# Expert layers of a routed FFN: hidden layer produced transposed, hi and lo token parts in one product, two layers alternated on TensorE

### Which function is being tuned?

```python
gate_logits = jnp.einsum('bsd,ed->bse', x, gate_w)
top_v, top_i = jax.lax.top_k(gate_logits, TOP_K)
gates = jax.nn.softmax(top_v, axis=-1)
...
for e in range(NUM_EXPERTS):
    h = jax.nn.relu(jnp.einsum('bsd,fd->bsf', x, w1[e]))    # 256 -> 1024
    y = jnp.einsum('bsf,df->bsd', h, w2[e])                 # 1024 -> 256
    out = out + combine[..., e, None] * y
```

### What was edited?

Layer 1 takes the weights as the stationary operand and the transposed tokens as the moving one, hi and lo side by side (256 columns), so that the hidden values come out with the hidden index on the partitions and need no transposing. The lo weights take 128 columns of hi tokens. The two halves of each PSUM block are added: ScalarE copies one, VectorE adds the other, ScalarE applies relu and rounds to the hi part, VectorE makes the lo part. Layer 2 takes both parts of the weights, now stored interleaved, in one product of 512 columns, and its halves are added in `gated`, ScalarE first, VectorE second. On TensorE, layer 2 of tile j and layer 1 of tile j+1 alternate in eight slices, and `rows_T(j+2)` now stands ahead of them. GpSimd's gather and scatter are as they were. The preparation of the layer 2 weights writes the interleaved layout.

```diff
+            def layer1(j, par, w, f):
+
+                dst = h_ps[f // 2][:, f % 2 * 2 * P:(f % 2 + 1) * 2 * P]
+                if f % 2 == 0 and live(j - 1, ST):
+                    wait(pe, hsum_done, (j - 1) * 4 + f // 2 + 1)
+                for c in range(DC):
+                    at = c * F + f * P
+                    w_hi, w_lo = (part[:, at:at + P] for part in w)
+                    g = gT_sb[:, par].rearrange("p (i c t) -> p c i t", i=2, c=DC)[:, c]
+                    nc.tensor.matmul(dst, w_hi, g, start=(c == 0), stop=False)
+                    last = nc.tensor.matmul(dst[:, 0:P], w_lo, g[:, 0], start=False, stop=(c == DC - 1))
+                if f % 2 == 1:
                     last.then_inc(hps_done, 1)
 
+            def layer2(j, par, w, f):
+
+                if f % 2 == 0:
+                    wait(pe, hlo_done, j * 4 + f // 2 + 1)
+                h_hi, h_lo = (hT_sb[par][:, part, f * P:(f + 1) * P] for part in range(2))
+                nc.tensor.matmul(y_ps[par][:, :], h_hi, w[:, f * 2 * D:(f + 1) * 2 * D], start=(f == 0), stop=False)
+                last = nc.tensor.matmul(y_ps[par][:, 0:D], h_lo, w[:, f * 2 * D:f * 2 * D + D], start=False, stop=(f == FC - 1))
+                if f == FC - 1:
+                    last.then_inc(yps_done, 1)
+
             def step4(j, par):
 
-                for half in range(2):
-                    wait(pe, relu_done, j * 2 + half + 1)
-                    if live(j - 1, ST):
-                        wait(pe, hlo_done, (j - 1) * 2 + half + 1)
-                    transpose(hT_ps[half], hidden_sb[:, half * 512:(half + 1) * 512], 4, hTps_done)
-                if live(j + 1, ST):
-                    layer1(j + 1, 1 - par)
                 if live(j + 2, ST):
                     rows_T(j + 2, par)
-                w = expert(j, 1)
+                w2_of = pairs_of(E + expert(j))
+                if live(j + 1, ST):
+                    w1_of = split(expert(j + 1))
+                    wait(pe, gT_done, j + 2)
                 wait(pe, y_done, j - 1)
...
+                for f in range(FC):
+                    layer2(j, par, w2_of, f)
+                    if live(j + 1, ST):
+                        layer1(j + 1, 1 - par, w1_of, f)
...
             def step4(j, par):
...
+                if live(j - 1, ST):
+                    wait(act, yps_done, j - 1)
+                for q in range(5):
+                    if q < 4:
+                        wait(act, hps_done, j * 4 + q + 1)
+                        if live(j - 1, ST):
+                            wait(act, hlo_done, (j - 1) * 4 + q + 1)
+                        nc.scalar.copy(h_sb[:, q * 2 * P:(q + 1) * 2 * P].rearrange("p (f t) -> p f t", f=2),
+                                       lead_of(q)).then_inc(hlead_done, 1)
+                    if q > 0:
+                        a, b = (q - 1) * 2 * P, q * 2 * P
+                        wait(act, hsum_done, j * 4 + q)
+                        nc.scalar.activation(hT_sb[par][:, 0, a:b], h_sb[:, a:b], ACT.Relu).then_inc(hhi_done, 1)
                 if live(j - 1, ST):
                     gated(j - 1, 1 - par)
...
             def step4(j, par):
 
...
+                for q in range(5):
+                    if q < 4:
+                        h = h_sb[:, q * 2 * P:(q + 1) * 2 * P].rearrange("p (f t) -> p f t", f=2)
+                        wait(dve, hlead_done, j * 4 + q + 1)
+                        nc.vector.tensor_tensor(h, rest_of(q), h, ALU.add).then_inc(hsum_done, 1)
+                    if q > 0:
+                        a, b = (q - 1) * 2 * P, q * 2 * P
+                        wait(dve, hhi_done, j * 4 + q)
+                        nc.vector.scalar_tensor_tensor(hT_sb[par][:, 1, a:b], h_sb[:, a:b], 0.0, hT_sb[par][:, 0, a:b],
+                                                       ALU.max, ALU.subtract).then_inc(hlo_done, 1)
+                if live(j - 1, ST):
+                    gated(j - 1, 1 - par)
                 if live(j + 2, ST):
                     rows_out(j + 2, par)
+
+            def gated(j, par):
+
+                wait(dve, ylead_done, j + 1)
+                nc.vector.scalar_tensor_tensor(y_sb[:, par], y_ps[par][:, D:], slot_gate[:, col(j)], y_sb[:, par],
+                                               ALU.mult, ALU.add).then_inc(y_done, 1)
```

More of the change, by code:

```diff
@@ L235, in lent @@
             return x_sb[:, a:a + 2 * n].rearrange("p (u n) d -> p u (n d)", u=2).bitcast(dt)
-        hT_sb, xg_sb, gT_sb, y_sb = lent(0, 2), lent(8, 1), lent(10, 1), lent(12, 1, F32)
-        hidden_sb = x_sb[:, 4:8, :].rearrange("p a b -> p (a b)")
+        hT_sb = [lent(0, 2), lent(4, 2)]
+        h_sb = work[:, 0:2].rearrange("p i a d -> p (i a d)")
+        xg_sb, gT_sb, y_sb = lent(8, 1), lent(10, 1), lent(12, 1, F32)
         row_sb = sb("row_sb", [P, 2, 1], U32)
@@ L248, in build @@
         within_ps, total_ps, slots_ps = bank[6], bank[7], bank[0]
-        h_ps, hT_ps, gT_ps, y_ps = bank[0:2], bank[2:4], bank[4][:, :].bitcast(F16), bank[5:7]
+        h_ps, gT_ps, y_ps = bank[0:4], bank[4][:, :].bitcast(F16), bank[5:7]
         total_sq = {(0, E): bank[3], (E, 2 * E - 2): bank[6], (2 * E - 2, 2 * E): bank[3]}
@@ L303, in build @@
             sem(n) for n in ("grow_done", "row_done", "gTps_done", "gT_done", "hps_done"))
-        relu_done, hTps_done = sem("relu_done"), sem("hTps_done")
-        hhi_done, hlo_done, yps_done, y_done, added, grow_first = (
-            sem(n) for n in ("hhi_done", "hlo_done", "yps_done", "y_done", "added", "grow_first"))
+        hlead_done, hsum_done = sem("hlead_done"), sem("hsum_done")
+        hhi_done, hlo_done, yps_done, ylead_done, y_done, added, grow_first = (
+            sem(n) for n in ("hhi_done", "hlo_done", "yps_done", "ylead_done", "y_done", "added", "grow_first"))
         LAG2, LAG3 = 6, 8
@@ L341, in split, with pairs_of, lead_of, rest_of @@
             return both[:, 0:UNIT], both[:, UNIT:2 * UNIT]
+        def pairs_of(k):
+            return w_sb[:, col(k)].rearrange("p a n -> p (a n)").bitcast(F16)
+        def lead_of(q):
+            return h_ps[q][:, :].rearrange("p (f i t) -> p f i t", i=2, t=P)[:, :, 0]
+        def rest_of(q):
+            return h_ps[q][:, :].rearrange("p (f i t) -> p f i t", i=2, t=P)[:, :, 1]
+        def split2(k, a, b):
+            both = pairs_of(k).rearrange("p (c i d) -> p c i d", i=2, d=D)
+            return both[:, a // D:b // D, 0], both[:, a // D:b // D, 1]
+        def raw2(k, a, b):
+            return unit(k)[:, a:b].rearrange("p (c d) -> p c d", d=D)
         HALF = UNIT // 2
@@ L602, in rows_T @@
                 transpose(gT_ps, xg_sb[:, par], 2 * DC, gTps_done, ident16[:, :])
[L604 to L615, removed]
@@ L617, in layer1 @@
-            def layer1(j, par):
-                w = expert(j, 0)
-                wait(pe, gT_done, j + 1)
-                for half in range(2):
[L622 to L627, removed]
-                    last.then_inc(hps_done, 1)
@@ L630, in step4, with expert @@
-            def step4(j, par):
-                for half in range(2):
-                    wait(pe, relu_done, j * 2 + half + 1)
-                    if live(j - 1, ST):
-                        wait(pe, hlo_done, (j - 1) * 2 + half + 1)
-                    transpose(hT_ps[half], hidden_sb[:, half * 512:(half + 1) * 512], 4, hTps_done)
-                if live(j + 1, ST):
-                    layer1(j + 1, 1 - par)
+            def expert(j):
+                return pe.value_load(exp_i[0:1, col(j)], min_val=0, max_val=E - 1)
@@ L639, in step4 @@
+            def step4(j, par):
                 if live(j + 2, ST):
                     rows_T(j + 2, par)
-                w = expert(j, 1)
+                w2_of = pairs_of(E + expert(j))
+                if live(j + 1, ST):
+                    w1_of = split(expert(j + 1))
+                    wait(pe, gT_done, j + 2)
                 wait(pe, y_done, j - 1)
[L643 to L648, removed]
@@ L649, in step4 @@
-                last.then_inc(yps_done, 1)
+                for f in range(FC):
+                    layer2(j, par, w2_of, f)
+                    if live(j + 1, ST):
+                        layer1(j + 1, 1 - par, w1_of, f)
             rows_T(0, 0)
             rows_T(1, 1)
-            layer1(0, 0)
+            w1_of = split(expert(0))
+            wait(pe, gT_done, 1)
+            for f in range(FC):
+                layer1(0, 0, w1_of, f)
             pe.wait_ge(wlo_done, SPLIT + 2)
@@ L684, in leading, with leading2 @@
                                          scale=w_scale[:, col(k)]).then_inc(whi_done, 1)
+            def leading2(k, half, count):
+                a, b = half * HALF, (half + 1) * HALF
+                plain(act, (wlo_done, count - half))
+                nc.scalar.activation(split2(k, a, b)[0], raw2(k, a, b), ACT.Copy,
+                                     scale=w_scale[:, col(k)]).then_inc(whi_done, 1)
             act.wait_ge(consts_in, 16)
@@ L792, in step3 @@
```

(26 more changed lines are left out.)

### What does the profiler show before the change?

The page is one execution under the profiler, slowest core; times in us unless marked ns, Lnnn a source line. Parts: engine busy times, 40 slices in busy tenths (PEclk is TensorE's granted clock), DMA queues, the critical chain, the costliest instruction groups (busy, mean ns, idle before and its releaser), DMA issues. The chain is left out here.

```text
span 534.0 us, 10383 instructions
## 1 busy us (share of the span) xinstructions
PE 419.9 (79%) x2568; PEld 284.7 (53%) x2569; DVE 268.3 (50%) x779; ACT 256.3 (48%) x499; POOL 229.4 (43%) x281
## 2 busy tenths in 40 slices
PE   6686456777669777761179999999999999999990
PEld 2343234554435544341137777777777777777770
DVE  2798769889817589879812222232222222232220
ACT  1576635566766667565024334444443334444430
POOL 0444628666314344313423454444554444444531
PEclk9899758888979798555579999999999999999996
DMA  7788920011471111600011222222222222222211
GB/s 195 242 264 274 346 89 1 1 39 39 136 260 50 60 59 59 223 25 0 4 37 21 43 46 40 48 41 39 39 39 40 44 44 41 48 39 39 39 22 20
DMA packets 22580, 41.84 MB, mean 78 GB/s; under 512 B 3393, under 2 KB 17090, under 8 KB 21410
## 3 DMA queue, kind: packets, MB, share of 16 engines
q1 hardware_dynamic: 12770, 23.01, 13.0%
q0 software_dynamic: 7488, 10.23, 12.0%
q10 hardware_dynamic: 2304, 8.39, 5.0%
HBM read 29.95 MB, written 9.57 MB: 74 GB/s over the span
## 5 line engine op out<-in xcount | busy, mean ns | idle before, releaser
L613 PE MATMUL bank<-w_sb,x_sb 128*128 x468 | 145.0, 310 | 1.8 <-ACT x_sb L832 1.2
L614 PE MATMUL bank<-w_sb,x_sb 128*128 x468 | 145.0, 310 | 0.0
L615 PE MATMUL bank<-w_sb,x_sb 128*128 x468 | 145.0, 310 | 0.0
L1272 DVE TENSOR_TENSOR x_sb<-bank,x_sb 128x512 f16<-128x512 f32 x78 | 50.4, 687 | 130.8 <-ACT x_sb L824 130.8
L931 POOL DMA_INDIRECT out<-x_sb,row_sb x39 | 62.4, 1599 | 91.9 <-ACT x_sb L832 91.2
L824 ACT CAST x_sb<-bank 128x512 f16<-128x512 f32 x78 | 42.0, 588 | 100.7 <-PE bank L458 100.7
L818 ACT ACTIVATE x_sb<-bank 128x512 f32<-128x512 f32 x78 | 46.6, 597 | 60.3 <-PE bank L615 60.3
L615 PEld LDWEIGHTS bank<-w_sb,x_sb 128*128 128x128 f16 x468 | 45.9, 98 | 22.3 <-issue 0.7
L613 PEld LDWEIGHTS bank<-w_sb,x_sb 128*128 128x128 f16 x468 | 45.9, 98 | 20.1 <-issue 3.4
L614 PEld LDWEIGHTS bank<-w_sb,x_sb 128*128 128x128 f16 x468 | 45.8, 98 | 18.1 <-issue 0.8
L919 POOL DMA_INDIRECT x_sb<-x_rows,grow_sb x39 | 39.5, 1014 | 31.0 <-POOL grow_sb L917 31.0
(11 more groups left out here) (164 smaller groups left out, 703.1 us busy)
## 6 DMA issues: line engine op xcount, KB each, us to landing
w_sb<-in_w ACTq DMA_DIRECT2D x16, 512.0 KB, 4.7
w_sb<-in_w SPq DMA_DIRECT2D x8, 1024.0 KB, 6.9
x_sb<-in_ctxT SPq DMA_DIRECT2D x16, 128.0 KB, 3.5
w_sb<-in_xq SPq DMA_DIRECT2D x4, 512.0 KB, 6.0
x_sb<-in_xr SPq DMA_DIRECT2D x1, 2048.0 KB, 8.4
w_sb<-w_sb SPq DMA_DIRECT2D x16, 128.0 KB, 2.4
out<-wkv_sb SPq DMA_DIRECT2D x16, 128.0 KB, 1.7
x_rows<-vgb_sb SPq DMA_DIRECT2D x16, 128.0 KB, 1.8
```

Source lines behind the costliest of these rows:

```text
L613: nc.tensor.matmul(dst, s_hi, m_hi, start=first, stop=False)
L614: nc.tensor.matmul(dst, s_hi, m_lo, start=False, stop=False)
L615: return nc.tensor.matmul(dst, s_lo, m_hi, start=False, stop=last)
L1272: nc.vector.tensor_tensor(hT_sb[:, 1, a:b], hT_ps[half][:, :], hT_sb[:, 0, a:b], ALU.subtract).then_inc(hlo_done, 1)
```

### What were the times without the change?

| | |
|---|---|
| time, median of 3 (range) | 537.62 us (537.39 to 537.95) |
| profiled execution: time / span | 536.28 us / 534.0 us |
| stage of the expert tiles | about 270 to 520 us of the span |
| 400 to 500 us: PE / PEld / DVE / ACT / POOL busy | 100.00 / 73.18 / 27.42 / 42.12 / 46.93 us, granted clock 1.00 |
| 265 to 290 us: PE busy, granted clock | 19.78 of 25 us, 0.80 |
| start of one scatter (L931) to the next | 399.04, 405.34, 411.65, 417.95: 6.30 us a tile |
| ScalarE copy 128x256 float32 PSUM to SBUF (L765) | 360 ns |
| VectorE add 128x256 float32 (L1145) | 410 ns |
| ScalarE gate multiply 128x256 from PSUM (L832) | 489 ns |

### Did it help?

The edit cost 16.3% of the run time.

The changed kernel takes 625.38 us (622.39 to 628.61) against 537.79 us for the kernel before: ratio 1.163, 95% interval 1.157 to 1.169. The direction was forecast; the 88 us are more than twice the forecast 35, and outside the range. Times are medians of runs in the faster of the chip's two states, except for a kernel run once; one run in the slower state, 612.75 us in the experiment with the register loads first, is left out.

What follows compares the result with a forecast made beforehand. TensorE waiting on the gather loop was the bound: 8.7 us plus a 5.43 us step, 14.2 us per two tiles, 7.1 each. About 37 tiles x 0.8 us, with clock loss +36 us, gave 573 us, range 545 to 597.

Steps and rivals of the forecast that it cites:

- The loop through the gather: Expert stage: rows_T at the step's start waits for the gather behind the scatter; rows land about 8.7 us after a step's end.
- TensorE's step of 5.43 us: Expert stage: TensorE's own step falls from 6.30 to about 5.43 us a tile as eight float32 transposes (0.87 us) go.
- The clock: TensorE in the expert stage: idling may lower its clock a little, taking the loss from +30 to +36 us.
- ScalarE and VectorE: Expert stage: ScalarE (8 x about 0.4 + 0.49 us) and VectorE (about 4.1 us) fit below TensorE's 5.43 us step.
- The strongest way to the other side: Expert stage: gather lands in time, TensorE stays the limit at 5.43 us, 34 us go, 504 us; chance of faster 0.17.

### Why was the prediction right in its direction and wrong in its size?

**The main cause.** The change makes TensorE do two things at the head of each step with nothing queued in front of them: wait for gathered rows, and load two expert numbers into registers. With GpSimd's gather taken one tile further ahead the changed kernel went from 625.38 to 575.92 us; with the register loads and their range checks left out as well, to 521.94 us; with nearly all address arithmetic on registers left out too (one fixed expert for all tiles), to 501.73 us, against about 537.5 us for the kernel before. The last two leave out the routing's choice of expert: they show costs, and no kernel that keeps the choice was faster than the one before. Each of these gains also contains the clock that came back with it, and the shares depend on the order: moving only the loads, to ahead of the wait, gave back 40 us (585.77 us).

**The loop through the gather: right.** The prediction said that the rows' transposes, moved to the start of TensorE's step, would wait for a gather that GpSimd issues only behind the scatter of the tile just finished, and that the rows would land about 8.7 us after a step's end. Measured: 8.80 us, from 408.04 to 416.84 us, with the gated result after 2.48 us where 2.5 had been estimated. In the kernel before, moving these transposes alone to the step's start gave 617.44 us (one run), 80 us more, so the place in the order is enough to lose time. That loop was tighter, though: it closed within one step, in 8.63 us, because the hidden values' transposes stood behind the waiting ones.

**TensorE's step of 5.43 us: the step that failed.** The prediction had two steps take 8.7 us for the loop and one whole step of 5.43 us behind it, 14.2 us. For the 5.43 us it took the distance of the products' starts and subtracted the eight transposes that fall away: 6.30 - 0.87 us. That is right for the array: with one fixed expert for all tiles a tile took 5.43 us (5.46 us without the shorter last ones). But it put at nothing, without a reason, what else TensorE's instruction stream does, and next to nothing for the clock. The step that follows a wait took 8.77 us instead of 5.43. Its excess of 3.34 us is 1.49 us of pause for the register loads and 1.7 us of half clock; some 0.15 us is left and was not traced. So two steps took 17.6 us, not 14.2.

**The register loads: missing in the sum.** Both kernels load two expert numbers a step. Before, TensorE was busy without a gap over them (290 to 500 us). In the changed kernel a pause of up to 1.5 us stands between transposes and first product of a step that waited; with the gather moved ahead, so that no wait came before it, it is 1.3 to 1.5 us in 22 of 26 steps, and with the loads left out it is gone. Half of that pause is about 0.7 us for each load with its range check, an estimate. The Trainium skill, page "DMA: Bandwidth & Descriptors", section "Latency and other measured facts", gives a floor of about 0.6 us for a `tensor_load`; the 0.7 us agree with it. Why the loads no longer hide is argued, not measured: products of 128 and 256 columns pass in 0.055 and 0.11 us, and each weight address costs several register instructions (286 in the program of two steps against 189 before), so the instruction stream doesn't get ahead of the array. Three things bear it out. Without the loads 54 us went; without the arithmetic 20 us more, though no column of a product was removed. And with the gather moved ahead the four steps without the pause each follow a step at a mean clock of 0.75, where a slower array gave the stream time.

**The clock: right in kind, too small.** The prediction allowed 6 us for it. The trace shows the lower level of 1.2 GHz (granted clock 0.50) from 400.69 to 404.92 us, after 2.82 us without rows and a 1.26 us pause, and a mean of 0.61 over 4.28 us in the next turn: 1.7 us in 17.6, or about 30 us over 18 such turns, an estimate. The Trainium skill, page "TensorE: Matmul & The Clock Gate", section "HAM oscillation — how this bites in real kernels", tells of loops whose wait for a DMA in each round lets the clock fall anew each round; the changed kernel's trace agrees, with the 0.50 and the 0.61 in two turns one after the other. Here the wait alone was not seen to do it every round: the kernel before with its rows' transposes first waited up to 1.9 us in each step, and its clock was 0.97 on average from 290 to 590 us. The clock is not a cause by itself: with the same products, no wait for rows and no loads it was 1.00 from 290 to 480 us.

**ScalarE and VectorE: right.** They were said to fit below TensorE's step, and with one expert for all tiles they kept up at 5.43 us a tile (VectorE 56.26, ScalarE 46.18 of 80 us busy).

**The strongest way to the other side: half right.** It was that the gather lands in time and TensorE runs at 5.43 us a tile, for 504 us. With the gather in time alone it was 575.92 us; the 504 us needed the register work gone as well (501.73 us).

### What carries over to other kernels?

Before moving a wait to the head of an engine's step, follow the loop that feeds it through every queue that works in order: here a gather behind a scatter, 8.8 us long, hidden as long as its rows were wanted 3.5 us into the step. When large products are cut into small ones, count the register loads and address arithmetic of the instruction stream as well as the columns; what hid behind products of 256 and 512 columns may not hide where many have 128. A pause that the profile puts down to "issue", or to an engine that had long been done, is the sign to look there.

### What did the runs show of the hardware that was not expected?

Two register loads a step, with their range checks, cost 54 us of 576 us when nothing ran in front of them (575.92 to 521.94 us), more than the 49 us that went when the gather was first taken ahead. Address arithmetic of TensorE's own stream, 249 register instructions fewer in two steps, was worth 0.50 us a tile (5.93 to 5.43 us). In the changed kernel the clock fell to its half level after a wait for rows and a pause (0.50 from 400.69 to 404.92 us), in nearly every second step; with pauses of 1.5 us alone it was 0.96 on average from 400 to 480 us.
